# A selective scan and a sparse expert layer in one launch: expert rows returned by scatter, B spread from DRAM, the softplus off VectorE, and one unread product of TensorE per scan step

### Which function is being tuned?

```python
# x: (4, 128, 16, 16), 1024 tokens of 128 channels
# first half: normalize, split the channels into 4 chunks of 32, a mamba block on each (16 sequences of 256)
xz = x @ in_proj_w.T;  xi, z = split(xz)                  # 64 inner channels
xc = silu(causal_conv4(xi) + conv_b)
dt, Bs, Cs = split(xc @ x_proj_w.T)                       # ranks 2, 16, 16
dt = softplus(dt @ dt_proj_w.T + dt_proj_b);  A = -exp(A_log)
h_t = exp(dt_t * A) * h_(t-1) + (dt_t * xc_t) * B_t       # 16 states for each channel
y = (sum over states of h_t * C_t + xc * D) * silu(z)
x = x + proj(layer_norm(y @ out_proj_w.T + skip * chunk))
# second half: 16 experts, two for each token, on t = layer_norm(x)
top_vals, top_idx = top_k(t @ router_w.T, 2);  w = softmax(top_vals)
x = x + sum over the two experts e of w_e * ((silu(t @ gate_w[e]) * (t @ up_w[e])) @ down_w[e])
```

### Which lines change?

- **Return.** Each token row goes out with two more columns, the place of its result and its weight (130 columns instead of 128). ScalarE's copy of an expert tile multiplies by the weight, and GpSimd scatters each tile to `rows_out` in token order as soon as it is copied. Two plain loads for each half bring the results back, TensorE adds the two rows of a token as it turns them, and the output is stored in quarters. The eight fetches and VectorE's combining go. The sum of the first half stands 8 tiles from the end of the stage, not 2; six unread products stand before the sum of the second half.
- **B.** ScalarE copies the 32 rows of B of a group once more, SP stores them to DRAM, and for each step two transfers broadcast a row over 64 partitions each into a ring of 4. TensorE's product and ScalarE's copy of B go.
- **Softplus of groups 1 to 3.** Four ScalarE operations, two GpSimd operations and one VectorE operation replace VectorE's seven; group 0 stays.
- **Weighing.** GpSimd weighs in steps 18, 21, ..., 48 (11 steps) instead of steps 1, 5, ..., 61 (16).
- **One unread product** of 512 columns at the head of TensorE's part of each step, into the bank that B had.

```diff
-POOL_WEIGHS = 4
+POOL_WEIGHS = range(18, 50, 3)
+RING_B = 4
+SLOT, WEIGHT, ROW = C, C + 1, C + 2
+SEND_TILE = 10
...
@@ SP
+            def spread_b(k):
+                gr, s = divmod(k, NS)
+                if s == 0:
+                    sp.wait_ge(S["raw_r"], gr + 1)
+                    sp.dma_start(b_rows[gr], raw_b[:, gr, :]).then_inc(S[f"b_rows{gr}"], 16)
+                    sp.wait_ge(S[f"b_rows{gr}"], 16)
+                if k >= RING_B:
+                    sp.wait_ge(S["u_r"], k - RING_B + 1)
+                for j in range(2):
+                    sp.dma_start(Bs[DI * j:DI * j + DI, k % RING_B, :], b_rows[gr][j * NS + s:j * NS + s + 1, :]
+                                 .broadcast_to([DI, N])).then_inc(S[f"Bs{k % RING_B}"], 16)
...
+            def load_results(hb):
+                sp.wait_ge(S[f"back{hb}"], 16 * TILES)
...
+                for i in range(PAIRS):
+                    sp.dma_start(got[:, i], rows_out[hb][i * TOP * T:(i + 1) * TOP * T].rearrange("(a p) c -> p a c", p=P))\
+                        .then_inc(S[f"got{hb}_{i}"], 16)
@@ GpSimd
-            def fetch(hb, c):
...
-                g.indirect_dma_start(out=got[:, c, :], out_offset=None, in_=rows_out[hb],
+            def give_back(n):
+                hb, i = divmod(n, TILES)
+                pool.wait_ge(S["row_r"], n + 1)
+                slot = rows[hb][:, i, SLOT:SLOT + 1].bitcast(U32)
+                g.indirect_dma_start(out=rows_out[hb], out_offset=bass.IndirectOffsetOnAxis(ap=slot, axis=0),
+                                     in_=rows[hb][:, i, 0:C], in_offset=None).then_inc(S[f"back{hb}"], 16)
+            def softplus_product(gr, i):
...
+                    g.tensor_tensor(lr[:, gr, :], lr[:, gr, :], lw[:, gr, :], ALU.add).then_inc(S["ls_r"], 1)
...
+                    g.tensor_tensor(lr[:, gr, :], lr[:, gr, :], dt[:, gr, :], ALU.mult).then_inc(S["lt_r"], 1)
...
-                if k % 6 == 2 and k // 6 in range(1, GROUPS):
-                    scan_source(k // 6)
+                if k % 4 in (2, 3) and k // 4 in range(1, GROUPS):
+                    softplus_product(k // 4, k % 4 - 2)
+                if k % 4 == 1 and k // 4 in range(2, GROUPS + 1):
+                    scan_source(k // 4 - 1)
@@ ScalarE
             def round_bc(gr):
                 act.wait_ge(S["bc_r"], gr + 1)
+                a.activation(raw_b[:, gr, :], bank[4 + gr][0:2 * NS, :], ACT.Copy).then_inc(S["raw_r"], 1)
                 a.activation(BC[:, gr, :], bank[4 + gr][:], ACT.Copy).then_inc(S["bch_r"], 1)
...
-            def copy_b(k):
...
+                row = rows[n // TILES][:, n % TILES, :]
+                a.activation(row[:, 0:C], bank[DOWN][:, 0:P], ACT.Copy, scale=row[:, WEIGHT:WEIGHT + 1]).then_inc(S["row_r"], 1)
@@ VectorE
-            for gr in range(1, GROUPS):
-                square_z(gr)
+            def softplus_end(gr):
+                dve.wait_ge(S["lt_r"], gr)
+                v.scalar_tensor_tensor(dt[:, gr, :], bank[dt_bank(gr)][:], 0.0, lr[:, gr, :], ALU.max, ALU.add)\
...
-                if k // 6 + 1 < GROUPS:
-                    softplus(k // 6 + 1, k % 6)
+                if k % 4 == 0 and k // 4 in range(2, GROUPS + 1):
+                    softplus_end(k // 4 - 1)
...
-            def combine(hb):
...
@@ TensorE
-                if k + 3 < STEPS:
-                    spread_b(k + 3)
+                t.matmul(bank[FILL][:], sel[:, 0, :], sel[:, 0:N // P, :], start=True, stop=True)
                 if k >= 2:
                     sum_state(k - 2)
...
+                    for j in range(TOP):
+                        o = t.matmul(bank[BACK_TURN[b // PB]][:, b % PB * P:(b % PB + 1) * P], got[:, b // PB, j * PB + b % PB, :], ident[:], start=j == 0,
+                                     stop=j == TOP - 1)
...
-                if n == MOE_SLOTS - 2:
+                if n == MOE_SLOTS - 8:
                     sum_tokens(0)
+            for _ in range(6):
+                t.matmul(bank[0][:], ident[:], X[:, 0, :], start=True, stop=True)
             sum_tokens(1)
```

More of the change, by code:

```diff
@@ L22 @@
 LOG1P = (2.00000001, 0.66666317, 0.40024839, 0.27961494, 0.28174741)
+_a = LOG1P[3] / LOG1P[4] / 2
+_b = (LOG1P[2] / LOG1P[4] - _a * _a) / 2
+BETA, GAMMA = _a / 2, _b - _a * _a / 4
+R1, R0 = LOG1P[1] - 2 * _a * _b * LOG1P[4], LOG1P[0] - _b * _b * LOG1P[4]
+ROOT = float(np.sqrt(LOG1P[4]))
+RING_B = 4
 BLK = N // P
@@ L66, in build @@
         bank = [ctx.enter_context(nc.psum_tensor(f"bank{i}", [P, N], F32)) for i in range(8)]
-        rows_in = [nc.dram_tensor(f"rows_in{hb}", (TILES * P, C), F32).ap() for hb in range(HALVES)]
-        rows_out = [nc.dram_tensor(f"rows_out{hb}", (TILES * P, C), F32).ap() for hb in range(HALVES)]
-        DECAY, B_BANK, STATE_SUM = (0, 1), 2, (7, 6, 7, 6)
+        rows_in = [nc.dram_tensor(f"rows_in{hb}", (TILES * P, ROW), F32).ap() for hb in range(HALVES)]
+        b_rows = [nc.dram_tensor(f"b_rows{gr}", (2 * NS, N), F32).ap() for gr in range(GROUPS)]
+        rows_out = [nc.dram_tensor(f"rows_out{hb}", (TOP * N + TILES * P, C), F32).ap() for hb in range(HALVES)]
+        DECAY, STATE_SUM, FILL = (0, 1), (7, 6, 7, 6), 2
         CHAIN = [bank[5][:, 0:T], bank[5][:, T:2 * T]]
         GATE_UP, TURN, TURN_HIDDEN, DOWN = (0, 1), 2, 3, 4
-        BACK_TURN = 7
+        BACK_TURN = (7, 6)
         def c_bank(k):
@@ L80, in pool_weighs @@
         def pool_weighs(k):
-            return k % POOL_WEIGHS == 1
+            return k in POOL_WEIGHS
         def weighed(k):
@@ L103, in build @@
         mean_w = sb("mean_w", [P, P])
-        cst = sb("cst", [P, 5])
+        cst = sb("cst", [P, 8])
         ident = sb("ident", [P, P])
@@ L121, in build @@
         u = sb("u", [P, 3, N])
-        Bs = sb("Bs", [P, 3, N])
+        Bs = sb("Bs", [P, RING_B, N])
         h = sb("h", [P, 3, N])
@@ L131, in build @@
         e1 = sb("e1", [P, BLK, 1])
-        w01 = sb("w01", [P, HALVES, TOP, BLK])
+        half_sum = sb("half_sum", [P, BLK])
         place = sb("place", [P, HALVES, TOP * BLK], U32)
@@ L141, in build @@
         skip_D = sb("skip_D", [P, P])
-        tok = sb("tok", [P, HALVES, N])
+        tok = sb("tok", [P, HALVES, TOP, BLK, ROW])
         xt = sb("xt", [P, 2, P])
@@ L147, in build @@
         hidt = sb("hidt", [P, 2, F])
-        rows = [sb("rows0", [P, TILES, C]), sb("rows1", [P, TILES, C])]
-        got = sb("got", [P, TOP * BLK, C])
+        rows = [sb("rows0", [P, TILES, ROW]), sb("rows1", [P, TILES, ROW])]
+        got = sb("got", [P, PAIRS, TOP * PB, C])
+        raw_b = rows[0].rearrange("p a c -> p (a c)")[2 * NS:4 * NS, 0:GROUPS * N].rearrange("p (g n) -> p g n", n=N)
         var_in_w = xc[:, 0, 0:P]
@@ L165, in build @@
         lw = dtx
-        eps_in, eps, zero, mln2, rest_row = (cst[:, i:i + 1] for i in range(5))
+        eps_in, eps, zero, mln2, rest_row, beta, root_gamma, r0 = (cst[:, i:i + 1] for i in range(8))
         def p(name):
@@ L171, in p @@
             return par[:, a:b]
-        names = ("x_in0 x_in1 par_in wg_in wu_in wd_in const0 const1 ident_r one_r sel0 sel1 sel_r A_r cen_r sq_r mean_r "
+        names = ("x_in0 x_in1 par_in wg_in wu_in wd_in const0 const1 const2 ident_r one_r sel0 sel1 sel_r A_r cen_r sq_r mean_r "
                  "var_r ln_r rstd_r norm_r chk_r xi_r z_r tap0_r conv_r xc_r zs_r bc_r dtraw_r dtr_r dtp_r bch_r bcl_r "
-                 "abs_r lz_r lw_r lq_r lp_r dt_r dtx_r edge_r pB pC Bs_r dA_r u_r scan_r hc_r hp_r Cs_r red_r y_r pg_r pc_p pc_r sD_r op_r y2_r "
+                 "abs_r lz_r lw_r lq_r lp_r sq1_r sq2_r aff_r ls_r lt_r dt_r dtx_r edge_r pC raw_r dA_r u_r scan_r hc_r hp_r Cs_r red_r y_r pg_r pc_p pc_r sD_r op_r y2_r "
                  "pj_r x1_r tn_r tok_p tok_r lg_r L_r top_r topi_r dif_r ex_r sum_r w0_r w1_r eq_r rank_r "
                  "over_r nt_r end_r beg_r spot_r pick_r plf_r place_r in_r ownf_r owner_r xt_p xt_r g_r th_r m_r "
-                 "hid_r ht_p ht_r yd_r row_r got_w got_r sum_p res_r  out_d rest0 blank_r blank_d").split()
+                 "hid_r ht_p ht_r yd_r row_r sum_p res_r  out_d rest0 slot_r blank0 blank_r blank_d").split()
+        names += [f"b_rows{gr}" for gr in range(GROUPS)] + [f"Bs{i}" for i in range(RING_B)]
         names += [f"sent{hb}" for hb in range(HALVES)] + [f"back{hb}" for hb in range(HALVES)]
         names += [f"rows_in{hb}_{i}" for hb in range(HALVES) for i in range(len(LOADS))]
-        names += [f"rows_out{hb}" for hb in range(HALVES)]
+        names += [f"got{hb}_{i}" for hb in range(HALVES) for i in range(PAIRS)]
         S = {n: ctx.enter_context(nc.semaphore(n)) for n in names}
@@ L213, in _ @@
             for hb in range(HALVES):
-                sp.dma_start(rows_in[hb].rearrange("(i p) c -> p i c", p=P),
-                             blank[:].rearrange("p (o c) -> p o c", o=1).broadcast_to([P, TILES, C]))\
-                    .then_inc(S["blank_d"], 16)
+                sp.dma_start(rows_in[hb].rearrange("(i p) c -> p i c", p=P), rows[1][:]).then_inc(S["blank_d"], 16)
```

(111 more changed lines are left out.)

27 lines of the change are left out of this document (4 added, 23 removed).

### What did one profiled run look like?

How to read it: one execution, slowest core, us unless ns; L and a number is a source line. 1 busy time by engine, 2 the same in 40 slices (tenths; PEclk the granted TensorE clock), 3 DMA queues, 4 the chain that set the end, 5 groups by cost and what they waited for, 6 DMA issues and landing times.

```text
span 310.8 us, 3808 instructions
## 1 busy us (share of the span) xinstructions
PE 252.2 (81%) x936; PEld 125.8 (40%) x936; DVE 206.3 (66%) x381; ACT 187.1 (60%) x404; POOL 149.6 (48%) x146
## 2 busy tenths in 40 slices
PE   7779529769999979899598796977999899999301
PEld 5552103223234423335333332545766466666200
DVE  1574988999999997999769884543564444447003
ACT  2678765765668966887258861678446456665200
POOL 8200276898788876786399970000045007100170
PEclk9979855995799998999879999999799999999855
DMA  7999200000000000000000061000001921302311
GB/s 242 348 306 336 85 0 2 1 0 0 0 0 2 0 1 0 1 0 2 8 17 18 18 176 26 2 1 2 0 25 45 309 83 51 86 1 70 93 53 49
DMA packets 25396, 19.11 MB, mean 61 GB/s; under 512 B 928, under 2 KB 23712, under 8 KB 25376
## 3 DMA queue, kind: packets, MB, share of 16 engines
q1 hardware_dynamic: 24208, 16.39, 17.7%
q0 software_dynamic: 1024, 2.10, 2.2%
q10 hardware_dynamic: 144, 0.38, 0.3%
HBM read 11.26 MB, written 7.60 MB: 61 GB/s over the span
## 4 chain that ended last, share of the span: by engine, by line
PE 36%; POOL 8%; DVE 7%; issue 7%; ACT 3%; DMA 1%; POOLq 0%; DVEq 0%; ACTq 0%
PE bank L770 24%; PE bank L952 5%; POOL u L295 3%; PE bank L944 2%; DVE h L620 2%; POOL got L319 2%; PE bank L926 1%; POOL hc L303 1%; POOL rows_in L311 1%; PE bank L902 1%; PE bank L898 1%; ACT L470 1%; DMA got<-rows_out,place 1%; DVE hc L628 1%; DVE th L729 1%
## 5 line engine op out<-in xcount | busy, mean ns | idle before, releaser
L295 POOL TENSOR_TENSOR u<-dtx,Bs 128x512 f32<-128x512 f32 x64 | 84.3, 1328 | 21.7 <-ACT Bs L431 13.8
L770 PE MATMUL bank<-hc,ident 128*128 128x512 f32 x128 | 78.4, 698 | 5.3 <-POOL hc L303 3.5
L620 DVE TENSOR_TENSOR_SCAN h<-bank,u 128x512 f32<-128x512 f32 x64 | 77.1, 1212 | 2.4 <-ACT bank L438 2.0
L438 ACT ACTIVATE bank<-dt,cst,A 128x510 f32<-128x510 f32 x64 | 49.8, 778 | 11.2 <-DVE h L620 10.2
L770 PE MATMUL bank<-BC,sel 64*128 64x512 f32 x128 | 39.6, 552 | 20.2 <-DVE hc L628 16.1
L770 PE MATMUL bank<-Wgu,xt 128*128 x92 | 51.1, 637 | 3.8 <-DVE hid L736 1.9
L431 ACT ACTIVATE Bs<-bank 128x512 f32<-128x512 f32 x64 | 37.7, 589 | 23.1 <-PE bank L770 21.6
L729 DVE SCALAR_TENSOR_TENSOR th<-th,bank 128x256 f32<-128x256 f32 x46 | 19.3, 420 | 40.2 <-ACT th L504 40.2
L504 ACT ACTIVATE th<-bank,cst 128x256 f32<-128x256 f32 x46 | 21.8, 473 | 37.4 <-PE bank L770 37.2
L770 PEld LDWEIGHTS bank<-BC,sel 64*128 64x128 f32 x128 | 15.4, 202 | 66.7 <-DVE hc L628 37.6
L311 POOL DMA_INDIRECT rows_in<-tok,place x16 | 16.0, 998 | 53.5 <-DVE place L661 50.2
(11 more groups left out here) (126 smaller groups left out, 302.6 us busy)
## 6 DMA issues: line engine op xcount, KB each, us to landing
rows_in<-blank SPq DMA_DIRECT2D x2, 1472.0 KB, 15.3
Wgu<-gate_w SPq DMA_DIRECT2D x1, 2048.0 KB, 10.0
Wgu<-up_w SPq DMA_DIRECT2D x1, 2048.0 KB, 15.6
rows_out<-rows SPq DMA_DIRECT2D x4, 512.0 KB, 4.9
rows<-rows_in SPq DMA_DIRECT2D x4, 384.0 KB, 4.3
rows<-rows_in SPq DMA_DIRECT2D x2, 448.0 KB, 5.9
X<-x SPq DMA_DIRECT2D x2, 256.0 KB, 4.4
rows<-rows_in SPq DMA_DIRECT2D x2, 256.0 KB, 2.8
```

Source lines behind the costliest of these rows:

```text
L295: g.tensor_tensor(u[:, k % 3], dtx[:, k // NS, :], Bs[:, k % 3], ALU.mult).then_inc(S["u_r"], 1)
L438: a.activation(inner[0], inner[1], ACT.Exp, scale=A[:, s:s + 1], bias=zero).then_inc(S["dA_r"], 1)
L620: v.tensor_tensor_scan(h[:, k % 3], bank[DECAY[k % 2]][:], u[:, k % 3], 0.0, ALU.mult, ALU.add)\
L770: return t.matmul(o, w, r, start=start, stop=stop).then_inc(S[name], 1)
```

### How long did it take before?

| What | Value |
|---|---|
| measured time, median of 3 runs (range) | 318.7 us (313.0 to 320.3) |
| the profiled execution: its own time / its span | 312.5 us / 310.8 us |
| busy PE / PEld / DVE / ACT / POOL | 252.2 / 125.8 / 206.3 / 187.1 / 149.6 us |
| scan of step 0 starts (timeline) | 42.3 us |
| scan of step 18 / 34 / 50 starts | 85.0 / 117.4 / 156.1 us |
| last weighing ends | 188.7 us |
| last copy of an expert tile ends | 291.4 us |
| DVE and POOL busy from 60 to 100 us | 38.6 and 35.5 of 40 us |
| DVE and POOL busy from 140 to 172 us | 26.0 and 23.7 of 32 us |

### What was predicted before the run?

VectorE bound the first 18 steps before, GpSimd after; TensorE led the expert tiles. Gains of about 7, 3, 3 and 8 less about 2 gave 19 us of 312.5; predicted 297 us, 287 to 308.

### What happened to the run time?

Change in run time: +1.1%.

The changed kernel takes 316.5 us (median of 4 runs, 316.2 to 317.0), beside 316.0 us (313.0 to 320.3) for the kernel before; ratio 1.0108 with a 95% interval of 1.0084 to 1.0132. Medians and ranges here are over all runs, while ratios and intervals leave out the slow runs, those over 1.5% above the fastest of the same kernel: of the kernel before 313.0 and 313.3 us are left here, which is why the ratio is above that of the medians. The changed kernel is slower by about 1%. The forecast was 297 us. The profiled execution took 316.95 us, its span is 315.2 us.

A forecast was written before the change was run, and what follows sets the result against it.

The forecast's parts named there:

- the 2 put against the change: Losses: extra copies of B on ScalarE ahead of the first sigmoid, and longer token sums, about 2 us together.
- The unread product takes the place of the one removed, and costs nothing: TensorE in the scan steps: the added unread product replaces the removed one, at a cost of nothing.
- GpSimd, with about 36 us of work, would lead the first 18 steps: First 18 scan steps, 42.7 us before: VectorE falls to about 33 us, GpSimd leads with about 36; gain about 7.
- Its terms for VectorE before: First 18 steps before, bound by VectorE: scan 1.21 and weighing 0.66 us per step, three softpluses of some 5 us each.
- The cost at the start: Ahead of the first sigmoid: extra copies of B on ScalarE, within about 2 us that also covers longer token sums.
- Two gains of about 3 us behind step 18: Steps 18 to 50: fewer GpSimd waits for B, about 3 us; steps 50 to 64: weighings leave GpSimd, about 3.
- The rival that was named, B landing too late in every step: Scan: 256 KB broadcasts land late, each step lasts 2.5 us, scan 160, kernel about 320; no separate chance given.
- The end: From the last tile's copy: 19.4 us, mostly eight fetches in a row, becomes about 11; gain 8.
- The expert stage: Expert tiles, led by TensorE, keep their work; longer token sums share about 2 us of loss with B's copies.

### Why was the prediction wrong?

- **The main cause.** The change won 9.4 us at the end, close to the forecast 8, and took 11 us of work off VectorE. It gave that back by three waits that the forecast did not have: an unread product on TensorE that could not run beside another one (8.2 us in the steps from 18 on), a wait of GpSimd for VectorE in the first 18 steps (6.0 us), and the first rows of B, which landed late (first scan at 46.0 us; 40.9 with the transfer freed). Each was taken out alone, and its section got shorter by that much. With the three taken out together, and everything else of the change kept, the kernel took 296.7 us, 0.936 of the kernel before (0.929 to 0.943). As written it took 316.5 us, 1.011 of the kernel before. This is shown by experiment, not only argued.

- **That 296.7 us meets the forecast 297 is in part luck.** By sections of the two traces (the traced execution of the kernel before took 312.5 us) that kernel is 15.0 us shorter than the kernel before, where the forecast added up 19: 7.2 us in the first 18 steps (forecast 7), 9.4 at the end (8) and 1.7 up to the first scan (not forecast), while steps 18 to 50 lost 1.1 us (a gain of 3 was forecast), the steps from 50 on gained nothing (3) and the expert stage lost 2.2 (of the 2 put against the change).

- **"The unread product takes the place of the one removed, and costs nothing" (failed).** A product was counted as a product. The spreads of B and C used 64 rows of the array each and ran side by side, two in 0.51 us. The unread one uses 128 rows and started 0.42 us behind C's spread, and a round of a step took 1.71 us. Put on 64 rows, the same product started 0.01 us after C's spread and the round took 1.49 us, 0.22 less. In a stretch of the steps with the chain (the small operations that follow for each finished group) TensorE had no slack with 128 rows: busy 13.92 of 14.10 us; on 64 rows the same work took 12.80 us. The 46 steps from step 18 on got 8.2 us shorter on 64 rows (111.7 to 103.5); without the product they got 5.8 us shorter. A mean duration hides this: the page before gave 552 ns for a spread's mean, but 39.6 us busy for 128 of them, 0.31 us each.

- **GpSimd, with about 36 us of work, would lead the first 18 steps (work right, wait missed).** It was busy for 33.6 us, but the steps took 41.3 us. GpSimd's product dt*xc stood one step behind the VectorE operation that it waits for, while GpSimd runs ahead of VectorE; it idled for 6.0 us in three waits. With dt*xc four steps later the 18 steps took 35.3 us. The forecast added up what GpSimd does and not where in its order it stands still. Its terms for VectorE before (1.21 and 0.66 us a step, three times 5 us) add up to 48.7 us, more than the 42.7 of the section, as GpSimd weighed five of the 18 steps; VectorE was busy 41.1 us, so that it set these steps holds.

- **The cost at the start was put on ScalarE's copies of B (wrong cost).** What delayed the first scan was the transfer: the store of B's first group was issued behind 3 MB of blank rows and took 14.4 us to land, so the first scan started at 46.0 us instead of 42.3. With the blank rows sent in pieces later it started at 40.9 us, earlier than before the change in spite of the copies, and the kernel took 311.5 us, 0.986 of the kernel before.

- **Two gains of about 3 us behind step 18 (failed).** In steps 18 to 50 the forecast took VectorE and GpSimd to be near balance and counted on GpSimd's waits for ScalarE's copy of B; from step 50 on it took GpSimd to lead and counted on the weighings that leave it. With the unread product on 64 rows, the steps from 18 on took 103.5 us against 103.7 before: no gain. In steps 18 to 50 of the kernel before, GpSimd was busy for 51.9 of 71.1 us, TensorE for 63.0 and VectorE for 63.3: the waits were read from the engine with the most slack of the three, and VectorE's work stayed as it was (63.8 of 70.3 us on 64 rows). In the stretch of the chain TensorE was the busiest, 12.50 of 13.40 us before and 12.31 of 12.80 on 64 rows. From step 50 on GpSimd lost 3.0 us of work, but VectorE, which took the weighings, gained 2.2, and the section took 33.3 us instead of 32.6. Which operation sets these steps was not isolated.

- **The rival that was named, B landing too late in every step, did not come.** The broadcasts land in a median of 3.0 us, and behind the first steps of the changed kernel GpSimd has no wait for them; with the three waits taken out it has five, 7.5 us in all, not one in every step. The Trainium skill says in "DMA: Bandwidth & Descriptors", "Issuing engines are not separate DMA queues", that transfers started by any engine run on the same 16 DMA engines and interleave. That bears on the first store instead, and the traces agree as far as they go: it landed 14.4 us after its issue with the blank rows ahead of it, 1.7 us without them, but all of these were issued on one queue.

- **The end (right).** From the last tile's copy to the end 10.0 us instead of 19.4; forecast 11. One scatter behind the last tile replaces eight fetches in a row.

- **The expert stage (size off).** It lost 3.5 us, where with the copies of B about 2 were put down. Of these 1.3 us stand in the first ten tiles, where the mean granted clock was 0.89 and 0.94 before; with the three waits taken out it was 0.94 there too, and the stage lost 2.2 us. The sums of the first half hold TensorE for 1.95 us between two tiles, whose copies start 3.42 us apart instead of 1.85. ScalarE's copy with the weight takes 0.37 us instead of 0.28; that this costs anything is not shown.

### What carries over to other kernels?

Before a product is called free because it takes the place of another, look at the rows that both use: here two products on opposite halves of the array started 0.01 us apart, and one on all rows started 0.42 us behind its neighbour. When an engine takes over work, add up its order as well as its work: a wait placed one step behind its source costs the lead that the engine had. And when a new small transfer feeds the first step, look at what was issued ahead of it.

### What was not expected of the hardware?

- Two 64-row products of 512 columns took 0.51 us together; a 128-row product started 0.42 us behind a 64-row one. On opposite halves the pair started 0.01 us apart, and a round of a step fell from 1.71 to 1.49 us.
- The start of the first scan, behind the queued transfers, varied from 46.0 to 49.6 us over one profiled execution each of five kernels that are nearly alike up to there; with the blank rows moved it was 40.9 and 40.6.
- Transfers of 256 KB for each step, 125 GB/s in steps 0 to 18, beside GpSimd's and VectorE's work left their durations as they were: GpSimd's input 1.28 us (1.33 before), the scan 1.22 us (1.21 before).
